# A two-layer graph network: attention with folded biases and paired batches, three recurrent steps in plain float32, and new engine orders

**Profile.** How to read it: one execution, slowest core, us unless ns; L and a number is a source line. 1 busy time by engine, 2 the same in 40 slices (tenths; PEclk the granted TensorE clock), 3 DMA queues, 4 the chain that set the end, 5 groups by cost and what they waited for, 6 DMA issues and landing times.

```text
span 124.6 us, 2340 instructions; the slowest of 8 cores (120.9 to 124.6 us)
## 1 busy us (share of the span) xinstructions
PE 113.0 (91%) x787; PEld 104.1 (84%) x787; DVE 96.2 (77%) x343; ACT 84.4 (68%) x218; POOL 23.4 (19%) x39
## 2 busy tenths in 40 slices
PE   6996799999999999999999999998779999999920
PEld 2795799999899999979999899996767999998710
DVE  0042287999699999988688668588899999999981
ACT  4017035928799797966676576667539999899950
POOL 0002000400000000211700400500073254213570
PEclk9999679999999999999999999999999999999997
DMA  4999993000000000000000000000000000011123
GB/s 94 226 207 249 330 359 124 0 0 0 0 3 8 0 0 0 5 0 0 0 0 0 5 0 0 0 0 0 5 3 0 0 0 3 0 47 42 44 84 126
DMA packets 3611, 6.12 MB, mean 49 GB/s; under 512 B 528, under 2 KB 2064, under 8 KB 3472
## 3 DMA queue, kind: packets, MB, share of 16 engines
q1 hardware_dynamic: 3456, 5.85, 16.4%
q10 hardware_dynamic: 144, 0.13, 0.3%
HBM read 4.93 MB, written 1.05 MB: 48 GB/s over the span
## 4 chain that ended last, share of the span: by engine, by line
PE 59%; DVE 16%; ACT 10%; DMA 7%; SPq 3%; issue 1%; POOL 1%; POOLq 1%; DVEq 0%
PE bank L718 56%; DMA weight_xT_sb<-weight_x_t 7%; ACT gate L550 3%; ACT h1T L531 2%; DVE cell L652 2%; ACT gate L536 2%; ACT projected L485 2%; PE bank L798 2%; DVE gate L642 2%; DVE gate L638 2%; DVE stats L392 2%; DVE hidden_hi L660 1%; DVE fresh L660 1%; POOL rstd L470 1%; SPq L415 1%
## 5 line engine op out<-in xcount | busy, mean ns | idle before, releaser
L550 ACT ACTIVATE gate<-bank,gate_bias 128x256 f32<-128x256 f32 (+2 forms) x92 | 41.0, 523 | 11.6 <-PE bank L718 11.6
L718 PE MATMUL bank<-state_hi,wih_hi 128*128 128x256 f32 (+2 forms) x92 | 26.4, 310 | 0.0
L718 PE MATMUL bank<-state_hi,wih_lo 128*128 128x256 f32 (+2 forms) x92 | 26.0, 305 | 0.0
L718 PEld LDWEIGHTS bank<-state_hi,wih_hi 128*128 128x128 f32 x92 | 17.4, 189 | 0.6
L718 PEld LDWEIGHTS bank<-state_hi,wih_lo 128*128 128x128 f32 x92 | 17.3, 189 | 0.4
L536 ACT ACTIVATE gate<-cell 128x256 f32<-128x256 f32 (+2 forms) x26 | 12.0, 470 | 7.8 <-DVE cell L652 6.9
L718 PE MATMUL bank<-state_lo,wih_hi 128*128 128x256 f32 (+2 forms) x92 | 16.9, 311 | 0.0
L372 POOL TENSOR_TENSOR hidden_lo<-fresh,hidden_hi 128x256 fp32r<-128x256 f32 (+1 forms) x7 | 5.9, 844 | 55.0 <-DVE fresh L660 53.6
L718 PE MATMUL bank<-hidden_hi,whh_hi 128*128 128x256 f32 (+1 forms) x56 | 15.5, 303 | 0.5 <-DVE hidden_hi L660 0.5
L718 PE MATMUL bank<-hidden_hi,whh_lo 128*128 128x256 f32 (+1 forms) x56 | 14.9, 291 | 0.0
L470 POOL TENSOR_TENSOR rstd<-rstd,neg_half 128x2 f32<-128x2 f32 x16 | 11.2, 708 | 16.5 <-DVE rstd L400 16.5
(11 more groups left out here) (99 smaller groups left out, 228.5 us busy)
## 6 DMA issues: line engine op xcount, KB each, us to landing
x<-wih_t SPq DMA_DIRECT2D x4, 256.0 KB, 7.0
x_sb<-x SPq DMA_DIRECT2D x1, 1024.0 KB, 9.8
out<-y SPq DMA_DIRECT2D x8, 128.0 KB, 1.9
weight_xT_sb<-weight_x_t SPq DMA_DIRECT2D x3, 256.0 KB, 8.6
mixed_probT<-whh_t SPq DMA_DIRECT2D x3, 256.0 KB, 7.6
third_sb<-third SPq DMA_DIRECT2D x1, 640.0 KB, 7.4
weight_xT_sb<-weight_x_t SPq DMA_DIRECT2D x1, 192.0 KB, 3.1
first_sb<-first ACTq DMA_DIRECT2D x1, 128.0 KB, 3.3
```

The costliest lines, as they stand in the source:

```text
L550: act.activation(gate_tile(n, gate), gate_psum(n, gate), ACT.Tanh, bias=gate_bias[:, w:w + 1], scale=(1.0 if gate == GG else 0.5) * (1.0 i ...
L718: return nc.tensor.matmul(dst, lhsT, rhs, start=start, stop=stop)
```

**Starting point.**

- Time, median of 3 runs: 126.69 us (125.06 to 126.88)
- Span of the profiled execution (slowest core): 124.6 us; its eight cores 120.9 to 124.6
- TensorE products (PE), busy: 113.0 us, 91%
- TensorE weight loads (PEld): 104.1 us, 84%
- VectorE (DVE): 96.2 us, 77%
- ScalarE (ACT): 84.4 us, 68%
- GpSimd (POOL): 23.4 us, 19%

**Computes.**

```python
h = relu(einsum('ts,bsh->bth', adj, x @ Wg0 + bg0))
h = relu(einsum('ts,bsh->bth', adj, h @ Wg1 + bg1))
for p in range(1, 5):                      # skip p: windows of p positions
    nw = T // p
    wins = h[:, :nw * p, :].reshape(B * nw, p, H)
    last = lstm_last(Wih[p-1], Whh[p-1], bih[p-1], bhh[p-1], wins)
    h = h.at[:, arange(nw) * p + (p - 1), :].set(last)
x = layernorm(x + h)

Q, K, V = x @ Wq + bq, x @ Wk + bk, x @ Wv + bv
scores = einsum('bnh,bmh->bnm', Q, K) / sqrt(128) + adj * alpha
scores = where(adj == 0, -1e9, scores)
refined = softmax(scores) @ V @ Wo + bo + x
delta = gamma * (einsum('nm,bmd->bnd', adj, refined) - refined)
refined = refined + delta * (adj.sum(axis=1) > 0)
return layernorm(x + refined)
```

**Change tried.** The attention biases are no longer applied as columns or rows of their own: each weight matrix gets its bias, less its column's sum, spread over its rows, and the transposed input gets 1 added as it is copied, which gives the same sums since a normalised row sums to zero. The output bias goes into the folded value matrix in the same manner. Batches are stored in pairs, element by element, so that one statistics instruction gives both batches' statistics; the aggregation drops out. The second norm reads the output's bank directly. Steps 21, 24 and 25 multiply the former state by plain float32 weights (HF) in place of HH and HL, so the states of 20, 23 and 24 are not split. Transposed x comes in eight parts, all issued ahead of the recurrent weights. Copies of VAL and MA may run on VectorE. All orders and the assignment of banks are new (only TensorE's order is shown).

```diff
-THIRD = ("ident", "adj", "WqT", "WkT", "WvT", "Wo", "bq", "bk", "bv", "bo")
-N_COLUMNS = 2 * 4 * MAX_SKIP + 4
+THIRD = ("ident", "adj", "WqT", "WkT", "WvT", "Wo", "bo")
+N_COLUMNS = 2 * 4 * MAX_SKIP + 5
...
-X_PARTS = [(0, 2), (2, 4), (4, 8), (8, 12), (12, 16)]
+X_PARTS = [(0, 2), (2, 4), (4, 6), (6, 8), (8, 10), (10, 12), (12, 14), (14, 16)]
...
+XW:0 XW:1 AGG1:0 AGG1:1 HW:0 XW:2 HW:1 XW:3 AGG2:0 AGG2:1 AGG1:2 AGG1:3 IH:1 IL:1 HW:3 IH:0 IL:0 HW:2 AGG2:3 IH:6 IL:6
+AGG2:2 IH:3 IH:2 IL:3 IL:2 IH:7 IH:4 HH:7 IL:4 IL:7 HL:7 IH:5 IH:10 IH:8 IL:10 IL:5 IL:8 IH:9 HH:5 HL:5 IH:11 IL:9
+IL:11 HH:9 HL:9 HH:11 HL:11 IH:12 IL:12 IH:13 IL:13 IH:14 HH:13 HL:13 IL:14 IH:15 IL:15 IH:16 IL:16 HH:14 HL:14 HH:16
+HL:16 IH:17 IL:17 IH:18 IH:19 IL:18 IL:19 HH:17 HL:17 HH:19 HL:19 IH:21 IH:20 IL:20 IL:21 HH:20 HL:20 IH:22 IH:23 MT:0
+IL:22 IL:23 HF:21 HH:23 HL:23 IH:25 IH:24 LNT:0 IL:24 FOLD:0 LNT:1 HF:24 LNT:2 LNT:3 IL:25 XT:0 RES:0 RES:1 XT:1 HF:25
+VAL:1 KQ:0 VAL:0 XT:3 KQ:1 SCORE:0 XT:2 LNT:7 SCORE:1 LNT:6 KQ:2 KQ:3 LNT:4 LNT:5 VAL:3 SCORE:2 MA:0 XT:7 SCORE:3
+VAL:2 KQ:7 VAL:7 MA:1 OUT:0 XT:6 SCORE:7 RES:3 XT:4 RES:2 OUT:1 KQ:6 MA:2 XT:5 KQ:4 SCORE:6 KQ:5 VAL:6 SCORE:4 SCORE:5
+MA:7 MA:3 OUT:2 VAL:4 RES:7 OUT:7 OUT:3 MA:6 VAL:5 RES:6 MA:5 MA:4 OUT:6 RES:4 OUT:4 RES:5 OUT:5
...
+wlo:0 wlo:2 wlo:4 wlo:6 LO:6 LO:4 LO:9 LO:15 rs1:0 rs1:1 rs1:3 rs1:2 rs1:7 rs1:6 rs1:4 rs1:5 rs2:0 rs2:1 rs2:2 rs2:7
+rs2:3 rs2:6 rs2:4 rs2:5
...
+        def in_pair(ap, b):
+            return ap[:, b // 2 * 256:b // 2 * 256 + 256].rearrange("p (d b) -> p d b", b=2)[:, :, b % 2]
...
-        def normalise(eng, n, stage, g, tile):
...
+        def statistics(eng, n, group, src, start):
+            for pair in range(start // 2, (start + group[1] - group[0]) // 2):
+                at = (group[0] - start) // 2 + pair
+                ins = eng.bn_stats(stats[n][:, at * 6:at * 6 + 6], src[:, pair * 256:pair * 256 + 256])
             return ins
+        def variance(eng, n, group):
+            if on_act(f"rs{n + 1}", ATTEND.index(group)):
+                eng.tensor_scalar(minus_mean[n][:, group[0]:group[1]], means_of(n, group), -1.0, None, ALU.mult)
+            return eng.tensor_scalar(rstd[n][:, group[0]:group[1]], squares_of(n, group), 1.0 / D, EPS, ALU.mult, ALU.add)
+        def unnormalised(n, g, b):
+            return in_pair(x1, b) if n == 0 else in_pair(side("OUT", g), b - ATTEND[g][0])
+        def normalised(n, b):
+            return in_pair(x1, b) if n == 0 else bat(y2, b)
...
             load_xT(2)
+            load_xT(3)
             sp.dma_start(second_sb[:], second).then_inc(second_loaded, 16)
+            load_xT(4)
+            load_xT(5)
             sp.dma_start(columns_sb[:], columns).then_inc(columns_loaded, 16)
+            load_xT(6)
+            load_xT(7)
             load_weights(ih_loaded, raw_ih, wih_t, 1, 1)
             load_weights(ih_loaded, raw_ih, wih_t, 2, 1)
             load_weights(hh_loaded, raw_hh, whh_t, 2, 2)
-            load_xT(3)
-            load_xT(4)
             load_weights(ih_loaded, raw_ih, wih_t, 3, 1)
...
-                if stage == "kq":
-                    act.wait_ge(done["KQ"], nth("KQ", n))
-                    if opens("kq", n):
-                        act.wait_ge(done["mt"], nth("mt", 0))
-                    return act.activation(cols(query, ATTEND[n]), side("KQ", n), ACT.Identity, bias=key_bias)
...
-                    act.wait_ge(done["rb"], nth("rb", n))
+                    act.wait_ge(done["sc"], nth("sc", n))
                     for b in range(*ATTEND[n]):
-                        ins = act.activation(bat(score, b), bat(score, b), ACT.Exp, bias=exp_bias[:, b:b + 1],
+                        ins = act.activation(bat(score, b), bat(score, b), ACT.Exp, bias=neg_max[:, b:b + 1],
                                              scale=-1.0, accum_out=exp_sum[:, b:b + 1])
...
+                    end("affsum", dve.reduce_sum(affine_sum[:], plain, AX.X))
+                    dve.wait_ge(done["affsum"], 1)
+                    return tt(affine_shift[:], qkv_bias, affine_sum[:], ALU.subtract)
+                if stage == "aff":
+                    dve.wait_ge(done["as"], nth("as", 0))
+                    return stt(out=by_batch(affine[:]), in0=over_columns(affine_shift, (0, 3)), scalar=1.0 / D, in1=plain,
+                               op0=ALU.mult, op1=ALU.add)
...
                     ts(kq[:], product[:, 0:128], SCALE, None, ALU.mult)
-                    cp(vo[:, 0:128], product[:, 128:256])
-                    ts(vo[:, 128:129], product[:, 384:385], SCALE, None, ALU.mult)
-                    return tt(shift_rows[:], product[:, 256:384], const["bo"], ALU.add)
+                    return stt(out=vo[:], in0=const["bo"], scalar=1.0 / D, in1=product[:, 128:256], op0=ALU.mult,
+                               op1=ALU.add)
                 if stage == "mt":
                     dve.wait_ge(done["MT"], nth("MT", 0))
                     product = side("MT", 0)
                     cp(mixT[:], product[:, 0:128])
-                    tt(mix_residualT[:], product[:, 0:128], const["ident"], ALU.add)
-                    return ts(small[:, 4:7:2], product[:, 128:131:2], SCALE, None, ALU.mult)
-                if stage == "ob":
-                    dve.wait_ge(done["OB"], nth("OB", 0))
-                    return cp(out_bias[:], side("OB", 0)[:, 0:128])
...
+                if stage == "st1":
+                    dve.wait_ge(done["y1"], nth("y1", n))
+                    return statistics(dve, 0, group, x1, group[0])
+                if stage == "st2":
+                    dve.wait_ge(done["OUT"], nth("OUT", n))
+                    return statistics(dve, 1, group, side("OUT", n), 0)
+                if stage in ("ep1", "ep2"):
+                    dve.wait_ge(done["st" + stage[2]], nth("st" + stage[2], n))
+                    return variance(dve, int(stage[2]) - 1, group)
+                if stage in ("nm1", "nm2"):
+                    which = int(stage[2]) - 1
+                    dve.wait_ge(done["rs" + stage[2]], nth("rs" + stage[2], n))
+                    for b in range(*group):
+                        ins = ts(normalised(which, b), unnormalised(which, n, b), mean_of(which, b), rstd[which][:, b:b + 1],
+                                 ALU.subtract, ALU.mult)
+                    return ins
                 if stage == "sc":
...
-                row_shift = value[:, group[0] * 130 + 128:(group[1] - 1) * 130 + 129:130]
-                if stage == "nt":
-                    dve.wait_ge(done["va"], nth("va", n))
-                    dve.wait_ge(done["sc"], nth("sc", n))
-                    return tt(neg_top[:, group[0]:group[1]], neg_max[:, group[0]:group[1]], row_shift, ALU.subtract)
-                if stage == "rb":
-                    dve.wait_ge(done["nt"], nth("nt", n))
-                    return tt(exp_bias[:, group[0]:group[1]], neg_top[:, group[0]:group[1]], row_shift, ALU.add)
                 if stage == "iv":
                     dve.wait_ge(done["ex"], nth("ex", n))
                     return dve.reciprocal(exp_inv[:, group[0]:group[1]], exp_sum[:, group[0]:group[1]])
                 if stage == "pr":
                     dve.wait_ge(done["iv"], nth("iv", n))
-                    for b in range(*group):
-                        ins = ts(bat(prob, b), bat(score, b), exp_inv[:, b:b + 1], None, ALU.mult)
-                    return ins
-                if opens("y2", n):
-                    dve.wait_ge(done["ob"], nth("ob", 0))
-                dve.wait_ge(done["OUT"], nth("OUT", n))
-                return tt(by_batch(cols(y2, group)), by_batch(side("OUT", n)), spread(out_bias[:], group), ALU.add)
+                    return tt(by_batch(cols(prob, group)), by_batch(cols(score, group)), over_columns(exp_inv, group),
+                              ALU.mult)
+                product, dst = {"va": ("VAL", value), "ma": ("MA", mixed_probT)}[stage]
...
-                    pe.wait_ge(third_loaded, 16)
-                    mm(dst[:, 0:128], const["WqT"], const["WkT"], True, True)
-                    mm(dst[:, 128:256], const["WvT"], const["Wo"], True, True)
-                    mm(dst[:, 256:384], const["bv"], const["Wo"], True, True)
-                    return mm(dst[:, 384:385], const["WqT"], const["bk"][:, 0:1], True, True)
+                    pe.wait_ge(done["aff"], nth("aff", 0))
+                    mm(dst[:, 0:128], bat(affine, 0), bat(affine, 1), True, True)
+                    return mm(dst[:, 128:256], bat(affine, 2), const["Wo"], True, True)
                 if stage == "MT":
...
-                    nc.tensor.transpose(dst[:, 0:128], mixing[:], const["ident"])
-                    mm(dst[:, 128:129], const["WkT"], bq_col, True, True)
-                    return mm(dst[:, 130:131], const["bq"], bk_col, True, True)
-                if stage == "OB":
...
-                        ins = nc.tensor.transpose(bat(dst, b - group[0]), bat(x1, b), const["ident"])
```

(59 more changed lines are left out.)

140 lines of the change are left out of this document (54 added, 86 removed), and 6 rows, old and new, of the table BANKS.

**Effect.** New time over old: 0.9417, so faster.

| | before | after |
|---|---|---|
| Time, median of 6 runs | 126.75 us (125.06 to 127.22) | 118.67 us (118.37 to 119.12) |
| Ratio after / before, with its 95% interval | | 0.9417 [0.9362, 0.9472] |
| Span of the profiled execution; its eight cores | 124.6 us; 120.9 to 124.6 | 116.8 us; 116.1 to 116.8 |
| Products of TensorE, busy | 113.0 us, 91% | 108.5 us, 93% |
| VectorE, busy | 96.2 us, 77% | 91.5 us, 78% |

Ratios are taken over undisturbed executions alone, so they can differ from the ratio of the medians beside them, and where cores 0 to 3 ran at a lower clock (0.93) in both kernels, cores 4 to 7 alone are compared.

A forecast was written before the change was run, and what follows sets the result against it. The prediction took TensorE to set the pace nearly everywhere. Its terms for start, plain steps, attention's start, steady attention and tail summed to -5.0 us, taken as -4.3 for new hand-overs: 122.4 us, range 119.0 to 125.8.

The forecast's parts named there:

- TensorE sets the pace: Nearly whole kernel: TensorE is busy 91% of the span, and its product line is 56% of the chain of waits.
- most of VectorE's relief is off the path: Of some 9 us taken from VectorE, most is off the path; it ends waits only at 108 to 115 us and tail.
- Start: Kernel's start: TensorE's 1.8 us wait for transposed x, issued behind three weight loads, goes as x is issued first: -1.6 us.
- Plain steps: Recurrent steps made plain: twelve gates cost about +0.7 us, the 0.43 us split between steps falls out, about -0.7 us.
- Attention's entry: Where attention starts: transposes and residual products of groups 0 and 1 go ahead of the last recurrent product, -1.8 us.
- Steady attention: Middle of attention: stays at TensorE's work, less the small bias products, -0.6 us.
- Tail: From 116.89 us, 7.7 us long: loses the 0.42 us output copy and 0.15 us of aggregation per group, -1.0 us.
- New hand-overs eat some: Whole kernel: discount on the summed gain for new hand-overs, from -5.0 us to -4.3 us.
- The other side: Strongest other way: slower every-second-element access, and late weights holding up first recurrent steps, could each add 2 us or so: 126.5 us.

**Why the prediction was right in direction and missed in size.**

The main cause, outright: TensorE had the same work (102.0 us of products both times) and waited less for it, because the engines' orders and the order of the loads were remade together. With everything new but the orders the kernel took 128.04 us, slower than before (ratio 1.0299 [1.0176, 1.0423]); with the orders from step 14 on new as well it took 124.17, and with all of them 118.67 (some 1.2 to 1.3 us of the first two are waits that only these mixtures have). Of the 7.9 us that the span of the slowest core lost, 2.7 lie at the start (up to 50 us or so) and 4.5 between the start and the last product, 0.7 in the tail. Lost time is what is left of a stretch when its products are taken off at the distance from start to start that they keep where nothing holds them: waits, and products at half clock.

- **TensorE sets the pace; most of VectorE's relief is off the path.** Right for the algebra: with the new attention alone VectorE's busy time fell by 5.4 us (9 had been estimated for the whole change, in which it fell by 4.7) and the kernel became 2.3% slower. Wrong for the plain steps, below. The place was misread: VectorE ends the waits at attention's start, from 84 to 93 us on the chain of before, while from 108 to 115 us, where the prediction put it, the chain is on ScalarE in the middle of attention.
- **Start: 1.8 us of waiting for x goes, -1.6.** Too small, and put down to the wrong half of the change. The new loads alone, in the kernel before, moved 125.45 us to 124.78 (ratio 0.9979 [0.9953, 1.0006]): the first recurrent product then waited 2.0 us for its weights. Only the new early order, which has three more aggregations ahead of the first recurrent product, lets the weights come late; with old loads, that order waits 3.9 us for x and takes 124.94 us, and the new loads with the old early order take 124.17, where both new take 118.67. The gain also was larger than the wait, 2.7 us, since TensorE's granted clock stood at half (0.50) from 14 to 16 us and at 0.73 to 18 us behind the 1.8 us wait of before, and at 1.00 throughout after. The Trainium skill, "TensorE: Matmul & The Clock Gate", section "HAM oscillation — how this bites in real kernels", tells of a TensorE that waits for transfers, falls to half clock and starts the next work cold; this trace agrees, except that one core of the kernel before (core 0) waited 3.1 us for x and kept its clock at 1.00.
- **The slowest core counts.** The prediction took core 7's wait as the kernel's. In the profile of before, the wait for this part of x was 3.1 us on core 0, 0.3 to 1.8 on five others and none on cores 4 and 6, and the spans 120.9 to 124.6; after, they lie between 116.1 and 116.8. The lost time at the start was 1.7 to 5.5 us before and 2.3 to 3.2 after. Part of the gain is that the cores' different landing times no longer reach the end.
- **Plain steps: +0.7 for the passes, -0.7 for the split, net 0.** The price was near: a plain pass took 389 ns by the mean (380 had been assumed), the steps 0.9 us more of products. Net 0 is what they are worth in the old order: there they took 0.9 us off the lost time and put 0.9 us of products in its place. But with the split steps put back into the kernel after it took 120.39 us, 1.7 more than without, although its products were 0.9 us shorter; without the splits 2.9 us less were lost. The splits stand on VectorE just where the first norms are due; with them back, transposes and residual products waited 0.8 and 0.7 us for normalised x, and the time lost from the first transpose of a state on rose from 0.8 to 3.1 us.
- **Attention's entry: -1.8.** Right in the mechanism (the 1.47 us wait for the last state and the 0.65 us wait for the first norm went, by transposes and residual products ahead of the last recurrent product), too small in size: 1.2 us less were lost between the first LNT and the first XT, 1.7 ahead of the first LNT and 0.5 in skip 3, 3.4 in all. The part before the LNT wasn't in the sum at all: the old order of steps 20 to 25 lost 2.6 us there in many small waits, which the table of long waits doesn't show.
- **Steady attention: -0.6, for small bias products.** These were 0.9 us, but none of them stood in steady attention: in the kernel before they ran at 23.7 to 24.4, 27.3 to 27.6 and 44.3 to 44.5 us, and the plain passes used them up. The 1.1 us that steady attention gained are lost time that the new order and the plain steps took away; with the new attention in the old order the loss grew from 1.8 to 2.3 us.
- **Tail: -1.0.** Near: 0.7 us, from 5.7 to 5.0 between the last product and the end. It comes from the new attention, as forecast: with that alone in the old order it was 5.1.
- **"New hand-overs eat some."** They did: between 22 and 49 us every core loses 1.2 us after and 0.3 at most before, 0.5 of it in a wait for GpSimd. The other terms were so much too small that the discount made the forecast worse.
- **The other side, 126.5 us by slow access at every second element and late weights.** The first half hardly happened: a product into every second column of a bank took 277 ns, the contiguous one of before 279; statistics over 256 interleaved elements took 420 ns where two of 128 took 0.48 us. Only the transposes that read every second element were a little slower, 285 ns against 276 (0.15 us for all sixteen by their distance from start to start). The Trainium skill, "SBUF — State Buffer", section "Door 1: The DMA port swizzle (why `[64,N]` ≈ `[32,N]`)", says that "any non-contiguous PSUM access pattern significantly slows down matmuls"; here the measured 277 ns disagree. The second half is a real cost, as the new loads without the new order show (2.0 and 3.1 us of waiting for weights); the early order of the change avoids it.

The step that failed is the sum: it priced each part of the change by the wait that it removes, as if the parts were independent, and took off a discount. Its largest miss is the term of attention's entry: 1.8 us priced by two long waits, 3.4 measured, as the many small waits ahead of it weren't in the sum. The terms that came out, start 2.7, entry with the end of skip 3 3.4, rest of attention 1.1, tail 0.7, make 7.9 us where the prediction had 5.0 and took 4.3.

How much of the 4.5 us between the start and the last product belongs to the late order and how much to the plain steps, four kernels show, all with the new attention: by lost time, plus the 0.9 us of products that the plain steps cost, 7.3 us with both old, 7.3 with the plain steps alone new, 5.3 with the order alone new, 3.3 with both new. The late order is worth 2.0 us by itself and the plain steps 2.0 us more, but only in the new order.

What stays open: why the wait for x differs so much between cores and between kernels with the same loads and nearly the same early order (on the slowest core 1.8 us before, 3.4 with the new attention alone, 3.1 with the old early order and loads in the kernel after); and which of the many moved jobs in the orders carries the gain, as they were taken back in two halves only.

**What to carry to other kernels.**

Loads and the order of the work that uses them are to be changed and priced together: moving one transfer ahead moves another back, and each half of such a change tested alone can show nothing or a loss where both give 5.5 us. Where a busy engine sets the pace, compare its products at their undisturbed distance with the span, stretch by stretch: the difference is the most that an order can give, and the list of long waits shows only a part of it. Work taken from another engine is worth what it does in the few microseconds in which the first one waits, so price it there and not by its total, and in the order that will run: the same three plain steps were worth nothing in the old order and 2 us in the new one.

**What the runs showed of the hardware that was not expected.**

- A wait can cost twice. Behind 1.8 us without products the granted clock was 0.50 from 14 to 16 us; behind 3.9 us, in the kernel after with the old loads, it was 0.50 from 14 to 20 us. But core 0 of the kernel before waited 3.1 us and its clock stayed at 1.00, so the second cost isn't sure.
- Interleaving two batches was free on TensorE's writes (277 against 279 ns) and nearly so on its reads for a transpose (285 against 276), and one statistics instruction then gives both batches' statistics in 420 ns, in place of two (0.48 us together when they overlap) and two aggregations of 162 ns.
- The same part of x comes at different times on the cores of one execution: before, the products that need it began at 14.2 us on core 0 after a wait of 3.1 us, at 12.3 us on core 5 after 1.0, and cores 4 and 6 did not wait for it at all. The slowest core sets the time.
